# An adaLN block with 8 experts on one core: the order at the start, in the chunk loop, in the last chunk and in the last blocks

**Profiler page.** One profiled execution on the slowest core, in us unless ns is written; L12 is line 12 of the kernel. 1 busy time (PEld: TensorE's weight loads), 2 busy tenths in 40 slices (PEclk: granted clock), 3 DMA queues, 4 the chain that ended last, 5 costly groups with the idle time before them and its releaser, 6 DMA issues.

```text
span 342.0 us, 8121 instructions
## 1 busy us (share of the span) xinstructions
PE 293.8 (86%) x1853; PEld 228.6 (67%) x1853; DVE 267.7 (78%) x921; ACT 248.6 (73%) x555; POOL 236.4 (69%) x370
## 2 busy tenths in 40 slices
PE   8588878998989899899678999999999989999910
PEld 7335445664655655565377999999999978888810
DVE  6898999999999989799775686996685666766540
ACT  2868989999898989989858666776677666666400
POOL 7984275668988787878558878878887735445460
PEclk9959999999999999999999999999999999999985
DMA  7333288436469887643487889778877777785000
GB/s 215 86 99 93 74 255 217 110 104 174 151 193 203 213 207 176 91 137 141 135 268 216 281 286 317 229 232 228 224 233 207 208 226 240 222 224 156 31 16 0
DMA packets 49429, 60.86 MB, mean 178 GB/s; under 512 B 5557, under 2 KB 38095, under 8 KB 49379
## 3 DMA queue, kind: packets, MB, share of 16 engines
q1 hardware_dynamic: 42806, 43.11, 48.2%
q0 software_dynamic: 6368, 16.82, 13.7%
q10 hardware_dynamic: 208, 0.41, 0.3%
HBM read 39.90 MB, written 20.87 MB: 178 GB/s over the span
## 4 chain that ended last, share of the span: by engine, by line
PE 52%; DVE 14%; issue 11%; ACT 8%; DMA 4%; POOL 3%; SPq 3%; ACTq 2%; DVEq 1%; POOLq 0%
PE bank L817 12%; PE bank L790 11%; DVE shared L1192 3%; PE bank L794 3%; PE bank L742 3%; PE bank L718 3%; PE bank L721 3%; PE bank L733 3%; PE bank L759 3%; PE bank L669 2%; ACT shared L916 2%; PE bank L692 2%; ACT shared L1019 2%; DMA x_in<-expert_rows 2%; PE bank L769 2%
## 5 line engine op out<-in xcount | busy, mean ns | idle before, releaser
L591 POOL DMA_INDIRECT out_dram<-shared,ids x71 | 73.1, 1029 | 41.2 <-DVE shared L1645 24.0
L516 POOL DMA_INDIRECT expert_rows<-rows,slots x64 | 64.6, 1009 | 17.4 <-issue 15.5
L817 PE MATMUL bank<-w_all,shared 128*128 x568 | 69.5, 276 | 1.5 <-DVE shared L1442 1.5
L817 PEld LDWEIGHTS bank<-w_all,shared 128*128 128x128 f32 x568 | 66.3, 192 | 1.9 <-issue 1.9
L1011 ACT ACTIVATE shared<-bank,par 128x256 f32<-128x256 f32 x100 | 41.0, 470 | 23.8 <-PE bank L790 23.7
L790 PE MATMUL bank<-shared,early 128*128 128x256 f32 x200 | 47.6, 381 | 1.2 <-ACT shared L1011 1.2
L479 POOL TENSOR_SCALAR zz<-rows,negm,rstd 128x128 f32<-128x128 f32 x64 | 32.0, 510 | 23.9 <-ACT rstd L993 18.6
L790 PEld LDWEIGHTS bank<-shared,early 128*128 128x128 f32 x200 | 36.1, 191 | 5.2 <-issue 1.3
L1459 DVE TENSOR_TENSOR shared<-bank,b_bc 128x256 f32<-128x256 f32 (+1 forms) x46 | 15.8, 362 | 30.3 <-PE bank L817 20.5
L471 POOL TENSOR_SCALAR xh<-x_in,negm,rstd 128x128 f32<-128x128 f32 x64 | 29.6, 472 | 7.1 <-DVE shared L1165 6.7
L1034 ACT ACTIVATE shared<-bank,par 128x256 f32<-128x256 f32 (+1 forms) x46 | 22.6, 513 | 8.2 <-issue 4.9
(11 more groups left out here) (212 smaller groups left out, 678.0 us busy)
## 6 DMA issues: line engine op xcount, KB each, us to landing
early<-in_L_ffn_W_dram SPq DMA_DIRECT2D x25, 256.0 KB
x_in<-expert_rows SPq DMA_DIRECT2D x15, 385.0 KB, 4.0
rows<-in_L_ffn_W_dram SPq DMA_DIRECT2D x21, 256.0 KB
x_in<-in_L_attn_x_dram SPq DMA_DIRECT2D x16, 256.0 KB, 3.2
rows<-gates_rows SPq DMA_DIRECT2D x32, 128.0 KB, 5.1
full<-expert_rows SPq DMA_DIRECT2D x10, 385.0 KB, 4.4
expert_rows<-pad_rows SPq DMA_DIRECT2D x9, 385.0 KB, 8.9
full<-expert_rows SPq DMA_DIRECT2D x11, 192.5 KB, 3.1
```

Of the source, the lines that this page charges most:

```text
L516: pool.indirect_dma_start(rows_dram, bass.IndirectOffsetOnAxis(ap=slots[:, c * CN + t:c * CN + t + 1], axis=0), rows[:, c % RR, t, :], Non ...
L591: pool.indirect_dma_start(out_rows, bass.IndirectOffsetOnAxis(ap=ids[:, u % IR, t:t + 1], axis=0), u_sb[:, k, t, :], None, bounds_check=T - 1,
L817: mm = pe.matmul((ps_q, ps_k)[k][:, t * D:(t + 1) * D], hid[:, k, f, t * P:(t + 1) * P], of_expert(w2_all, e, f * D, (f + 1) * D), start=( ...
```

**Starting point.**

- runs: 344.87, 346.22, 346.59 us (median 346.22)
- profiled execution: 343.75 us
- its span in the trace: 342.0 us
- mean granted clock of TensorE: 0.968
- busy TensorE / VectorE / ScalarE / GpSimd: 293.8 / 267.7 / 248.6 / 236.4 us
- chain that ended last, by engine: TensorE 52%, VectorE 14%, issue 11%, ScalarE 8%, DMA 4%

**Computes.**

```python
mod = (silu(c) @ wmod).reshape(32, 6, 1, 128)            # sa, ca, ga, sb, cb, gb
h = layernorm(x) * (1 + ca) + sa
# attention, cumulative sums along the 256 tokens of a sequence
K = exp(h @ Wk1.T + bk1);  S = cumsum(K * h) / (cumsum(K) + 1e-6)
Q = sigmoid(h @ Wq1.T + bq1);  O_ar = S * Q
E = concat([0, h[1:] - O_ar[:-1]])                       # the error
K2 = sigmoid(k * (shifted(h) @ Wk2.T + bk2));  S2 = cumsum(K2 * E)
O_ma = S2 * shifted(leaky(-Q scaled));  x = x + ga * ((O_ar + O_ma) @ Wproj.T + bproj)
# experts
h = layernorm(x) * (1 + cb) + sb
assign = argmax(h @ centroids.T)                         # one of 8
xn = layernorm(h) * ln_g[assign] + ln_b[assign]
y = relu(xn @ W1[assign] + b1[assign]) @ W2[assign] + b2[assign]
out = x + gb * (h + y)
```

**Change tried.** All of it is order, semaphore counts and where a number is kept; the arithmetic is the same, but for 36 more unread transposes.

1. Start. TensorE issues 30 unread transposes in `keys(1)`, behind the wait for the scan of chunk 0 and ahead of the wait for the modulated chunk. ScalarE takes the tanh of q of chunk 0 ahead of the modulation of chunk 1, and the one of k2 behind it.
2. Chunk loop. In the even iterations `route(r, 0)` goes behind the error's scan, and `route(r, 1)` behind the next statistics; in iteration 14 both go behind `o_ma`.
3. Last chunk. VectorE takes the statistics of tiles 0 and 1 behind `o_ma`. On ScalarE the roots of the tiles and the rows of the last chunks change places. TensorE issues 6 unread transposes ahead of the first tile.
4. The blocks' experts stay in registers of ScalarE and VectorE, read two in each iteration from j = 14 to 24, and the loads where they were used are gone.
5. Pairs. `hidden(j)` waits for two of the relus of j-1, and for the third only at its third group. The single last block leaves its fourth relu to ScalarE. Pairs 33 and 34 are `apart`: their second block's output goes to another bank, TensorE tells the two blocks apart, VectorE finishes each by four operations of its own (`block_out`), and GpSimd stores each as soon as it is done.

The diff, cut:

```diff
         def hidden_at(j, f):
-            if j >= NF and f == FC - 1:
+            if on_dve(j) and f == FC - 1:                  # on_dve: NF <= j < NJ - 1
                 return ps_h[:, 0:FT]
+        def apart(u):
+            return NJ - 3 <= u < NJ - 1
+        def out_at(u, t):
+            if apart(u) and t == 1:
+                return (ps_rank, ps_gate)[u % 2][:, 0:D]
+            return (ps_q, ps_k)[u % 2][:, t * D:(t + 1) * D]
...
             def store(u):
-                pool.wait_ge(b_u, u + 1)
                 for t in parts(u):
+                    pool.wait_ge(b_u, out_count(u, t))
...
             def keys(n):
-                pe.wait_ge(s_hT, 2 * (n + 1))
                 wait(pe, s_Sc, n)
                 if n == 0:
                     pe.wait_ge(s_wT, 2)
+                if n == 1:
+                    keep_going(30)
+                pe.wait_ge(s_hT, 2 * (n + 1))
...
             def hidden(j):
                 pe.wait_ge(b_zT, j + 1)
                 pe.wait_ge(s_w1[j % WR], landed(j, WR))
-                wait(pe, b_hidA, j)
+                if j > 0:
+                    pe.wait_ge(b_hidA, parts_made(j - 1, 0))
                 for f in range(FC):
-                    if f == FC - 1:
+                    if f == 2 and j > NF:
+                        pe.wait_ge(b_hidA, parts_made(j - 1, 2))
+                    if f == FC - 1 and on_dve(j):
                         wait(pe, b_hidD, j - NF)
...
+            keep_going(6, ps_q)
             turn_tile(0)
...
                 if c == NC - 1:                            # ScalarE
+                    sum_of(o)
                     act.preload_act_table_set("natural_log_exp_and_others")
                     rstd_of(NC - 3)
...
-                if c == NC - 1:
-                    rstd_of_tile(0)
-                    rstd_of_tile(1)
...
                 if c == -1:
-                    tanhs(0)
+                    tanh_q(0)
                     turned_x(1)
+                    tanh_k2(0)
...
             act.wait_ge(s_planned, 1)
+            rstd_of_tile(0)
             turned_z(NC - 3)
-            rstd_of(NC - 2)
+            rstd_of_tile(1)
             experts = [norm_of_expert(0)]
             sum_of(NC - 1)
+            rstd_of(NC - 2)
             experts.append(norm_of_expert(1))
             rows_of(NC - 3)
-            rstd_of(NC - 1)
...
+                if j == NF - NB // FS - 1:                 # ScalarE, and VectorE likewise
+                    act.wait_ge(s_planned, 4)
+                if NF - NB // FS - 1 <= j:
+                    for b in range(len(of_blocks), min(len(of_blocks) + 2, NB)):
+                        of_blocks.append(expert_of(act, NF + b // FS, b % FS))
...
-                if c == NC - 1:                            # VectorE
-                    tile_stats(0)
-                    tile_means(0)
...
-                if turn:
-                    route(r, 0)
                 if in_a(o):
                     z_stats(o, 0)
                     z_stats(o, 1)
...
-                if turn:
-                    route(r, 1)
+                if turn and not first:
+                    route(r, 0)
                 if in_a(o):
                     z_stats(o, 2)
                     z_stats(o, 3)
+                if turn and not first:
+                    route(r, 1)
...
                 if c == NC - 1:
-                    dve.wait_ge(s_b2, 16)
-                    normalise_tile(0)
+                    tile_stats(0)
+                    tile_means(0)
...
+            tile_stats(1)
+            tile_means(1)
+            dve.wait_ge(s_b2, 16)
+            normalise_tile(0)
             normalise_tile(1)
...
+                if apart(u):
+                    for t in parts(u):
+                        block_out(u, t)
+                    continue
```

84 lines of the change are left out of this document (57 added, 27 removed).

**Predicted.** The prediction summed along TensorE, nearly full with VectorE in the chunk loop and full in the tiles, to GpSimd's last store: 1.0 + 3.2 + 2.2 + 0 + 5.8 = 12.2 us off the 346.22 median gives 334.0, range 330.0 to 339.

**Outcome.** Faster: a run takes 3.8% less time than it did.

The changed kernel takes 333.58 us in the median of its runs (331.7 to 336.69), the kernel before 346.4 beside it: a ratio of 0.962, with a 95% interval of 0.9565 to 0.967. The ratios leave out the runs that lie over 1.5% above the fastest of their kernel, the profiled one of 336.69 among them. Run again it took 333.25 against 344.92, 0.965 (0.9625 to 0.9681). The forecast was 334.0 and 12.2 us less; measured are 12.8 and 11.7 less. The profiled execution took 336.69 us with a span of 335.0, a good 3 us more than the median. The granted clock was at 0.50 in it for a while at several places of stage A (18 to 20, 46 to 48 and 165 to 167 us among them). From 6 to 9 us its matmuls were slow too, four transposes of line 655 taking 1.06 us where the second profile has 0.60, though the row of the granted clock shows 1.00 there.

A forecast was written before the change was run, and what follows sets the result against it.

The forecast's parts named there:

- Start, 1.0: Before the loop: 30 transposes fill TensorE's idle time, keep the clock up, and gain 1.0 us, 1.5 at most.
- Rival 2: Start: the clock falls anyway, keys of chunk 1 follow 3.2 us later; -2.3 instead of +1.0, 337.3 us; chance 0.10.
- Loop, 3.2: Chunk loop: routing moved behind the error's scan removes TensorE's waits and lateness in even chunks, 3.2 us gained.
- The 0.48 goes whole: Chunk loop: the q projection's 0.48 us wait for the scan, in each of five even chunks, disappears entirely.
- Rival 3: Chunk loop: the wait reappears because VectorE is full; 0.3 us gained instead of 3.2, 336.9 us; chance 0.07.
- Last chunk, 2.2: Last chunk: tile statistics moved behind the error let TensorE start earlier, 2.2 us gained, bounds 1.2 and 3.2.
- counter-term of 0.4: Last chunk: SyncE's load of tile 13 waits for GpSimd's last scatter, charged 0.4 us (0 to 1.2).
- The 0.4 for ScalarE's order: Last chunk: square roots ahead of other ScalarE work start tile 1's hidden layer some 0.4 us earlier.
- Added loads, 0: Tiles 14 to 24: two register loads, 0.88 us, fit ScalarE's 1.07 idle; cost 0, bounds 0 and +1.0.
- Rival 4: Tiles 14 to 24: register loads are exposed and delay TensorE; 348 to 350 us; chance 0.07.
- Pairs and tail, 5.8: Paired blocks and final stores: 2.0 us from pairs starting earlier, 3.8 from the tail, 5.8 gained.
- rival 1: Pairs and tail: SyncE keeps the pairs' pace, tail gives 2.9; 5.8 becomes 3.6 us, 336.2 us; chance 0.13.

The follow-up runs named there:

- second profile: Profile from running the unaltered changed kernel again beside the kernel before; that repeat took 333.25 us against 344.92, ratio 0.965.

**Why the prediction held, point by point.**

The sum, 12.2 us, is within 0.6 of both measurements, its terms not all so; that it is so near is in part luck, since a single term is known to some 0.5 us at best and two of the reasons behind the largest were wrong. Of the signs that the prediction named, the full tiles, the stores 1.3 apart and the missing waits in even chunks and ahead of Mp came; the low clock behind the transposes, a sign of being wrong, came too, and so did SyncE's 4.5 to 4.8 us, with TensorE waiting for VectorE's relu and not for weights.

**Start, 1.0.** It is 0.3 to 1.1 by the stages (no transposes: 0.3 slower by the medians, which chance covers). The 1.1 is the forecast's own case, the clock staying up; but the clock fell in six of eleven profiles, and then 0.3 is left. (The prediction's own numbers, 2.08 - 1.12 - 0.7, give 0.26 for the keys' earlier end where it wrote 0.3 to 0.5.) Rival 2 described what happened in the six and priced it wrong: it gave -2.3. The step of it that failed is "the keys follow ... 3.2 later", carried on to the end: TensorE was to wait for VectorE's scan behind the keys anyway, and the delay goes into that wait. The Trainium skill ("TensorE: Matmul & The Clock Gate", "What's actually happening") calls the low clock the default that activity releases; the rows agree, in that the clock fell after waits of 2.1 to 2.7 us (though not after each: in five of eleven profiles it stayed up) and came back under work, and the early transposes show that filling one hole leaves the next.

**Loop, 3.2.** It is 3.2 or 3.7, by profiles that are alike up to chunk 3, some 0.6 per two chunks as worked out. Undone, it costs 4.5; the forecast had left out iteration 14, worth 0.4 to 0.7. "The 0.48 goes whole" held: of 2.6 us of waits from 55 to 150 us, 0.3 was left. Rival 3 fell: nothing of the wait came back.

**Last chunk, 2.2.** The stage is 1.9 to 2.0 shorter in two profiles, and 0.5 in the first, where the clock was at 0.50 from 165 to 167 us. Undone it costs 4.3, of which 1.6 in the profile is a clock that falls behind TensorE's wait of 2.09. The 1.0 that the forecast took off for the later place of tile 0 rests on no row; with it the size came out. The counter-term of 0.4 did not come: no wait for the rows of tile 13 is seen. Rows of tiles 6 to 9 were late, by 0 to 2.0, but in the kernel before as well, so they are not shown to be its price. The 0.4 for ScalarE's order is not to be seen: the hidden layer of tile 1 waits 0.25 instead of 1.16, but from tile 0 to tile 2 it is 3.81 + 6.11 us now and was 4.44 + 5.52.

**Added loads, 0.** Right, with a wrong price: 0.54 per load, not 0.44. The row was a pair of loads of which the first had begun under a relu, at 292.3. The Trainium skill ("DMA: Bandwidth & Descriptors", "Latency and other measured facts") has about 600 ns as the floor, nearer to it; the 1.4 us that the sum would have lost by that did not show, since the room of ScalarE in a tile is 1.9 us, not the 1.07 of one wait. Rival 4, the other side, was 0.8 us per tile away from starting to count; the run with six loads is that rival, 12 us.

**Pairs and tail, 5.8.** The tail is 3.5 us shorter in every profile of the table, for 3.8 in the forecast. The pairs are 2.0 shorter in the first, as forecast, but 0.5 and 0.6 in the other two, which is rival 1's price; seven profiles with the same code in the pairs lie between 42.1 and 43.5 us. By the medians 7.4 are lost when all of it is undone. So the sizes were right within that spread, their reasons not. The tail's gain was put down to the blocks being finished apart (0.3), and TensorE's earlier start in a pair to the shorter wait (nothing without the registers). Both came from VectorE's register loads (6.2 to 6.3 us by the two kernels that differ in them alone), which the forecast had counted only as "loads out of the way". Rival 1 was right in its mechanism: SyncE's 4.5 us bound the pairs. The kernel with SyncE's registers shows that its queue is the bound; that it acts by way of late rows, VectorE's statistics and its late relu, and not by way of the weights as the forecast said, is read from the waits, which went with it. Its price for the tail was wrong, since the tail does not depend on it.

Undone one by one the parts cost 0.3 + 4.5 + 4.3 + 7.4 = 16.5 us, more than the 11.7 to 12.8 of the whole. A part of that is seen, the clock that falls behind a longer wait (1.6). The rest, 2 to 3 us, stays open: it is of the size of four medians' chance.
